# A fourth picked column in the attention passes of a graph network, with a VectorE reorder and one copy moved to ScalarE

### Which function is being tuned?

```python
def _gat(x, edge_index, W, att_s, att_d, bias, heads, ch, neg_slope):
    h = (x @ W.T).reshape(n, heads, ch)
    a_s, a_d = (h * att_s[None]).sum(-1), (h * att_d[None]).sum(-1)
    src, dst = (edge_index[0], edge_index[1])
    logits = jax.nn.leaky_relu(a_s[src] + a_d[dst], neg_slope)
    m = jax.ops.segment_max(logits, dst, num_segments=n)
    ex = jnp.exp(logits - m[dst])
    denom = jax.ops.segment_sum(ex, dst, num_segments=n)
    alpha = ex / (denom[dst] + 1e-16)
    out = jax.ops.segment_sum(alpha[:, :, None] * h[src], dst, num_segments=n)
    return out.reshape(n, heads * ch) + bias
...
# edge MLP: v = relu([x[src], x[dst], edge_attr] @ W1 + b1) @ W2 + b2, segment_max over dst
```

### Which lines change?

In the attention passes 4 columns are picked instead of 3 (`SA = 4`), so that GpSimd gathers 12. The selectors, keys and digit planes become 512 wide instead of 384, there are four digit buffers instead of two, and the picks use three PSUM banks in turn instead of two. The third bank comes free because the destination's term is no longer spread over partitions by four TensorE products (`ad_sel`): it is loaded broadcast, by eight DMAs of 16 partitions each, and the scan reads it and the restart row where they lie. On VectorE the first pick's reduce moves between u and the maximum with the sloped u; the one-element copy of the running maximum moves from VectorE to ScalarE. ScalarE's order is one-hots 0 to 2, restart row, one-hot 3, six of the seven squares, the sloped copy, the seventh square. The MLP pass still picks 3.

```diff
+SA = 4
...
             def load_gat(layer, v, b):
...
-                need(eng, E["pad"], n - 1)
+                need(eng, E["adf"], n - 1)
...
-                eng.dma_start(ad[b][0:NQ, 0:cols(v), :].rearrange("q e h -> q (e h)"), quarters(aux, v)).then_inc(E[f"ld{b}"], 16)
...
+                for q in range(NQ):
+                    for h in range(2):
...
+                        p0 = q * F + h * F // 2
+                        eng.dma_start(ad[b][p0:p0 + F // 2, 0:c, :].rearrange("p e h -> p (e h)"), row.partition_broadcast(F // 2)).then_inc(E[f"ld{b}"], 16)
...
-                for j in range(SEL, count):
+                for j in range(SA if pass_ < 3 else SEL, count):
...
+            def pick(layer, x, k, c):
+                m = (k * SA + c) % (NB * SA)
+                if layer < 3:
+                    to, back = (1 if m == 0 else (m - 1) % 3), {0: 2, 1: 4, 2: 2, 3: 4}.get(m, 3)
+                else:
+                    to, back = (k + c) % 2, 2
...
                 def front(i, k):
...
-                    restart_row(b, c).then_inc(E["pr"], 1)
-                    need(eng, E["adf"], n)
-                    for h in range(2):
-                        last = eng.matmul(p_ad[:, 0:c], ad_sel[:, h, :], view(ad[b], h, [[2, c]], parts=NQ), start=(h == 0), stop=(h == 1))
-                    last.then_inc(E["pad"], 1)
+                    restart_row(b, cols(i, k)).then_inc(E["pr"], 1)
...
                     for k in range(NB):
                         source(i - (k == 0), (k - 1) % NB)
-                        pick(layer, i * NB + k, k % 2, 2)
+                        pick(layer, i * NB + k, k, SA - 1)
                         front(i, k)
                         first_picks(i if k + 1 < NB else i + 1, (k + 1) % NB)
...
                 def sloped(i, k):
...
+                    need(eng, E["mb"], n)
+                    need(eng, E["tm"], n - 1)
+                    copy(mb[b][:, 0:1], mb[1 - b][:, e:e + 1]).then_inc(E["mbc"], 1)
...
                     exps(i, k)
-                    if ahead:
-                        one_hots(i, k)
-                    refill(i if k + 1 < NB else i + 1, (k + 1) % NB)
-                    if ahead:
+                    if left > 3:
+                        for c in range(SA - 1):
+                            one_hot(layer, v + 3, c)
+                    if left > 1:
+                        refill(i if k + 1 < NB else i + 1, (k + 1) % NB)
+                    if left > 2:
                         restart(i if k + 2 < NB else i + 1, (k + 2) % NB)
+                    if left > 3:
+                        one_hot(layer, v + 3, SA - 1)
+                    if left > 4:
+                        squares(layer, v + NB, k % 2, range(NN - 1))
+                    if left > 1:
+                        sloped(i if k + 1 < NB else i + 1, (k + 1) % NB)
+                    if left > 4:
+                        squares(layer, v + NB, k % 2, range(NN - 1, NN))
                     ends_in(i, k)
-                    sloped(i if k + 1 < NB else i + 1, (k + 1) % NB)
...
-                    v_.tensor_tensor_scan(adf[b][:, 0:c], r_sb[b][:, 0:c], p_ad[:, 0:c], adf[1 - b][:, e - 1:e], ALU.min, ALU.max).then_inc(E["adf"], 1)
+                    v_.tensor_tensor_scan(adf[b][:, 0:c], p_r[b][:, 0:c], view(ad[b], 0, [[2, c]]), adf[1 - b][:, e - 1:e], ALU.min, ALU.max).then_inc(E["adf"], 1)
...
                     v_.tensor_tensor(xw[:, 0, 0:c], adf[b][:, 0:c], p_as[:, 0:c], ALU.add).then_inc(E["u"], 1)
-                    e = before(i, k)
-                    v_.tensor_copy(mb[b][:, 0:1], mb[1 - b][:, e:e + 1]).then_inc(E["mbc"], 1)
+                    v = i * NB + k
+                    if type(v) is not int or v + 2 < NC:
+                        picked(i if k + 2 < NB else i + 1, (k + 2) % NB, 0)
                     need(eng, E["u2"], n + 1)
                     v_.tensor_tensor(xw[:, 0, 0:c], u_sb[:, 0:c], xw[:, 0, 0:c], ALU.max).then_inc(E["lm"], 1)
...
+                    if left > 2:
+                        for c in range(1, SA - 1):
+                            picked(j, m, c)
                     sums(i, k)
-                    if ahead:
-                        picked(j, m, 2)
+                    if left > 2:
+                        picked(j, m, SA - 1)
```

More of the change, by code:

```diff
@@ L56, with nth @@
 SEL = 3
+SA = 4
 FT = F * TN
 FAR = float(2 ** 118)
-NKEY = NC * SEL
+NKEY = NC * SA
 def first(v):
     return min(v, NF) * L + sum(TAILS[:max(0, v - NF)])
+def nth(layer, x, c):
+    return x * SA + (layer * NC * SA + c) if layer < 3 else x * SEL + (3 * NC * SA + c)
 def need(eng, sem, value):
@@ L145, in build @@
         same_head = [sb(f"same_head{h}", [P, P]) for h in (1, 2)]
-        ad_sel = sb("ad_sel", [NQ, 2, P])
         w_node = [sb(f"w_node{l}", [P, 4, ROW]) for l in range(3)]
@@ L211, in build @@
         assert SEL * F <= P and P + 2 * SEL * SQ <= L
-        S0 = NT * F + NN * SEL * P // 2
+        S0 = NT * F + NN * SA * P // 2
         far = nodebuf[:, NT * F:S0].bitcast(bf16).rearrange("p (b k) -> p b k", b=NN)
-        kb = [nodebuf[:, S0 + k * SEL * P:S0 + (k + 1) * SEL * P] for k in range(2)]
-        ms = [nodebuf[0:3, S0 + 2 * SEL * P + k * SEL * P // 2:S0 + 2 * SEL * P + (k + 1) * SEL * P // 2].bitcast(bf16) for k in range(2)]
-        assert S0 + 3 * SEL * P <= 2 * TU * L
+        S1 = S0 + 2 * SA * P
+        kb = [nodebuf[:, S0 + k * SA * P:S0 + (k + 1) * SA * P] for k in range(2)]
+        ms = [nodebuf[0:3, S1 + k * SA * P // 2:S1 + (k + 1) * SA * P // 2].bitcast(bf16) for k in range(NB)]
+        assert S1 + NB * SA * P // 2 <= 2 * TU * L and NKEY <= 2 * L
         src_key = view(ad[0], 0, [[1, NKEY]]).bitcast(i32)
@@ L263, in build @@
         p_t, p_n = bank[0], bank[1:5]
-        p_sel = bank[4:6]
+        p_sel = [bank[4], bank[5], bank[2]]
         p_start, p_next = bank[5][:, 0:NT], bank[5][0:P - 1, P:P + 2]
@@ L415, in load_gat @@
                 n = layer * NC + v
-                need(eng, E["pad"], n - 1)
+                need(eng, E["adf"], n - 1)
                 tick(eng, "tickl")
-                eng.dma_start(ad[b][0:NQ, 0:cols(v), :].rearrange("q e h -> q (e h)"), quarters(aux, v)).then_inc(E[f"ld{b}"], 16)
-                load_r(v, b, E[f"ld{b}"])
[L421 to L425, removed]
+                c = cols(v)
@@ new lines, in load_gat @@
+                at, rest = (v, NF) if not isinstance(v, int) or v < NF else (NQ * first(v), 1)
+                for q in range(NQ):
+                    for h in range(2):
+                        if rest == 1:
+                            row = bass.AP(tensor=aux.tensor, offset=(at + q * c) * 2 + h, ap=[[1, 2 * c]])
+                        else:
+                            rows = bass.AP(tensor=aux.tensor, offset=q * L * 2 + h, ap=[[NQ * L * 2, NF], [1, 2 * L]])
+                            row = rows[v, :] if isinstance(v, int) else rows[bass.ds(v, 1), :].rearrange("v k -> (v k)")
+                        p0 = q * F + h * F // 2
+                        eng.dma_start(ad[b][p0:p0 + F // 2, 0:c, :].rearrange("p e h -> p (e h)"), row.partition_broadcast(F // 2)).then_inc(E[f"ld{b}"], 16)
@@ L426, in load_sel @@
+                load_r(v, b, E[f"ld{b}"])
+            def load_sel(layer, x, k):
+                n, w = layer * NC + x, (SA if layer < 3 else SEL) * P
+                row, planes = (keys[x, 0:w], digit[:, x * SA * P:x * SA * P + w]) if isinstance(x, int) else \
+                    (keys[bass.ds(x, 1), 0:w].rearrange("v k -> (v k)"),
+                     digit.rearrange("r (v k) -> r v k", v=NC)[:, bass.ds(x, 1), 0:w].rearrange("r v k -> r (v k)"))
                 need(eng, E["far"], n - 1)
@@ L427, in load_sel @@
                 tick(eng, "tickl")
-                eng.dma_start(kb[b], row.partition_broadcast(P)).then_inc(E[f"lk{b}"], 16)
-                need(eng, E["sel"], n * SEL - SEL)
+                eng.dma_start(kb[k % 2][:, 0:w], row.partition_broadcast(P)).then_inc(E[f"lk{k % 2}"], 16)
+                need(eng, E["sel"], nth(layer, x - (NB - 1), 0))
                 tick(eng, "tickl")
-                eng.dma_start(ms[b], planes).then_inc(E[f"lk{b}"], 16)
+                eng.dma_start(ms[k][:, 0:w], planes).then_inc(E[f"lk{k % 2}"], 16)
@@ L484, in node @@
                     eng.dma_start(h_all, table.rearrange("(p t) c -> p (t c)", t=NT)).then_inc(E["href"], 16)
-                for x in range(3):
-                    load_sel(step, x, x % 2)
+                for x in range(NB if step < 3 else 3):
+                    load_sel(step, x, x)
                 for u in range(NN):
@@ L501, in steps @@
                         load_gat(layer, v + 2, k % 2)
-                    if not isinstance(v, int) or v + 3 < NC:
-                        load_sel(layer, v + 3, (k + 3) % 2)
+                    if not isinstance(v, int) or v + NB < NC:
+                        load_sel(layer, v + NB, k)
                 def fill_x(i):
@@ L535, in _ @@
             for v in range(2, NB):
```

(138 more changed lines are left out.)

25 lines of the change are left out of this document (10 added, 15 removed), and 2 rows, old and new, of the table E.

### Where does the old version spend its time?

The page is one execution under the profiler, slowest core; times in us unless marked ns, Lnnn a source line. Parts: engine busy times, 40 slices in busy tenths (PEclk is TensorE's granted clock), DMA queues, the critical chain, the costliest instruction groups (busy, mean ns, idle before and its releaser), DMA issues.

```text
span 13860.9 us, 171036 instructions
## 1 busy us (share of the span) xinstructions
PE 11764.5 (85%) x42302; PEld 8108.7 (59%) x42302; DVE 11135.4 (80%) x14344; ACT 7006.0 (51%) x12615; POOL 10386.8 (75%) x10978
## 2 busy tenths in 40 slices
PE   3999999996599999999659999999966999999995
PEld 2666666664366666666436666666644666666663
DVE  6988888887588888888758888888875777777777
ACT  4555555554355555555435555555544544544542
POOL 6777777776777777777677777777767777777777
PEclk6988888887688888888778888888878999999997
DMA  2222222222111111111111111111112333333332
GB/s 88 82 80 79 77 78 79 76 79 64 32 44 46 44 44 45 45 44 46 36 33 44 46 44 44 45 45 44 46 41 85 103 104 103 102 104 104 102 104 67
DMA packets 696758, 908.35 MB, mean 66 GB/s; under 512 B 230550, under 2 KB 471100, under 8 KB 696044
## 3 DMA queue, kind: packets, MB, share of 16 engines
q1 hardware_dynamic: 231996, 457.29, 10.2%
q0 software_dynamic: 351504, 224.57, 9.0%
q10 hardware_dynamic: 113184, 225.69, 4.5%
HBM read 555.56 MB, written 351.12 MB: 65 GB/s over the span
## 4 chain that ended last, share of the span: by engine, by line
POOL 71%; issue 25%; DVE 3%; PE 1%; POOLq 0%; ACT 0%; DMA 0%; SPq 0%; DVEq 0%; ACTq 0%
POOL g L656 65%; POOL nodebuf L617 3%; POOL aux L626 2%; POOL auxx L626 1%; PE bank L757 1%; DVE x_nm L1190 0%; DVE g L1440 0%; DVE d_b L1487 0%; DVE mb L1476 0%; DVE dm_t L1494 0%; DVE o_sb L1497 0%; DVE adf L1460 0%; DVE xw L1489 0%; DVE h_sb L1450 0%; DVE xw L1473 0%
## 5 line engine op out<-in xcount | busy, mean ns | idle before, releaser
L656 POOL DMA_INDIRECT g<-table,idx x7611 | 7194.5, 945 | 2338.1 <-issue 2318.1
L757 PE MATMUL bank<-tab,oh 128*128 128x448 f32 x24696 | 6357.8, 416 | 0.0
L757 PEld LDWEIGHTS bank<-tab,oh 128*128 128x128 f32 x24696 | 5213.1, 217 | 1104.7 <-issue 652.3
L656 POOL DMA_INDIRECT g<-tablex,idx x2537 | 2398.1, 945 | 773.4 <-issue 773.4
L975 ACT ACTIVATE nodebuf<-nodebuf,key_at 128x384 bf16<-128x384 f32 x5488 | 2863.3, 602 | 30.7 <-DMA nodebuf<-digit 5.5
L757 PE MATMUL bank<-tab,oh_x 128*128 128x448 f32 x8232 | 1837.2, 374 | 0.0
L983 ACT ACTIVATE oh<-nodebuf 128x896 fp32r<-128x896 bf16 x1764 | 1614.7, 947 | 82.3 <-PE bank L757 19.1
L757 PEld LDWEIGHTS bank<-tab,oh_x 128*128 128x128 f32 x8232 | 1502.2, 188 | 229.7 <-issue 117.7
L1007 ACT ACTIVATE xw<-xw 128x512 f32<-128x512 f32 (+1 forms) x588 | 341.3, 580 | 2390.0 <-DVE xw L1480 2390.0
L783 PE MATMUL bank<-h_sb,w_as 128*128 128x512 f32 x1176 | 738.5, 714 | 657.2 <-DVE h_sb L1450 655.8
L1450 DVE STREAM_TRANSPOSE h_sb<-g 128x512 f32<-128x512 f32 (+1 forms) x588 | 623.2, 1060 | 832.8 <-DMA g<-table,idx 832.6
(11 more groups left out here) (262 smaller groups left out, 12783.1 us busy)
## 6 DMA issues: line engine op xcount, KB each, us to landing
state<-o_sb ACTq DMA_DIRECT2D x582, 288.0 KB, 2.9
nodebuf<-keys SPq DMA_DIRECT2D x784, 192.0 KB
g<-table,idx POOLq DMA_INDIRECT x7611, 2.3
auxx<-wide SPq DMA_DIRECT2D x97, 1056.0 KB
xd_in<-auxx SPq DMA_DIRECT2D x194, 512.0 KB
xe_t<-in_edge_attr SPq DMA_DIRECT2D x196, 256.0 KB
vmax<-o_sb ACTq DMA_DIRECT2D x194, 256.0 KB
g<-tablex,idx POOLq DMA_INDIRECT x2537, 2.4
```

What stands on the lines that cost most here:

```text
L656: eng.indirect_dma_start(o, None, t[:, :], bass.IndirectOffsetOnAxis(ap=idx[k][:, j:j + 1], axis=0)).then_inc(e_g[k][j // (W // 2)], 16)
L757: last = eng.matmul(o, hot[:, b, at], tab[:, a, b, :], start=False, stop=(b == NN - 1 and a == 1))
```

### How long did it take before?

| what | us |
|---|---|
| median of 3 runs | 13,865.59 (13,864.9 to 13,865.78) |
| the profiled execution, its time and its span | 13,862.75, 13,860.9 |
| TensorE, matmul, busy | 11,764.5 (85%) |
| VectorE busy | 11,135.4 (80%) |
| GpSimd busy | 10,386.8 (75%) |
| ScalarE busy | 7,006.0 (51%) |
| gathers of the attention passes on GpSimd (L656) | 7,194.5 busy, 2,338.1 idle before them (issue) |
| chain that ended last | GpSimd 71%, issue 25%, VectorE 3%, TensorE 1% |

### Did it help?

Run time went down by 1.6%.

The kernel after the change takes 13,644.05 us (median of 8 runs, 13,642.47 to 13,646.49) beside 13,865.29 us before it in the same series: ratio 0.984, 95% interval 0.9829 to 0.9851, 221 us less. The profiled execution took 13,640.4 us with a span of 13,638.7.

A forecast was written before the change was run, and what follows sets the result against it. With one gather fewer, a loop across engines was to bound the attention chunk: pieces summing to 15.95 us, about 16.03 with low-clock picks, so 0.22 x 588 = 130 us less, MLP pass unchanged: 13,735 us, range 13,490 to 13,990.

The forecast's parts named there:

- a loop across engines: Attention passes: a loop through TensorE, ScalarE and VectorE sets the chunk once a gather is gone, at 15.95 us.
- The loop's sum: Attention chunk: durations from transpose round to last subtraction add to 15.95 us, 0.3 us under the kernel before.
- transpose to the restart copy's end: First piece of the loop: transpose, source product, fourth pick, restart row, its ScalarE copy; 6.7 us without a 0.38 us wait.
- maximum to the last subtraction's end: Last piece of the loop, on VectorE in the attention passes: 4.0 us.
- low-clock picks: TensorE picks at low clock in the attention loop, expected to raise the chunk from 15.95 to about 16.03 us.
- TensorE's own work: TensorE's busy time per attention chunk with the added pick and without ad_sel products: put at 15.3 to 15.8 us.
- A denser TensorE should be granted more: Attention passes: more TensorE work raises its granted clock above 0.88, hence 15.3 to 15.8 us per chunk.
- The strongest counter-case: Attention passes: TensorE keeps its 0.88 clock, 16.6 us per chunk, about 14,070 us; slower by over 0.2% given chance 0.25.

### Why was the prediction right?

It said 13,735 us with a range of 13,490 to 13,990, and faster; measured was 13,644 us, 221 us less than before, where about 130 us less had been forecast. The mechanism, a loop across engines that takes over from the gathers, was right; the gain was put too small.

**Main cause.** The fourth picked column takes one gather of 1.25 us from each chunk, so 13 gathers (16.25 us) no longer set the chunk. Of the 1.25 us only 0.50 is realised, 15.75 us per chunk, because a loop across engines ends last instead: VectorE's transpose of the gathered rows, TensorE's source product with them, fourth pick and restart row, ScalarE's restart copy, fourth one-hot, six squares, one-element and sloped copies, then VectorE from the maximum to the next chunk's transpose. (The sloped copy is the one that ScalarE makes of u for the leaky relu; the squares are ScalarE's preparation of one-hots for a later chunk.) With one of the six squares moved behind the sloped copy the chunk fell to 15.13 us and the kernel to 13,293 us; with the seventh moved ahead the kernel took 14,392 us. Both directions show that the loop holds the chunk, since every engine executes the same instructions in all three and only their order on ScalarE differs.

**The loop's sum.** The prediction added the same pieces from the trace before to 15.95 us. Piece by piece they came as forecast: transpose to the restart copy's end 6.63 us (6.7 predicted), one-hot 0.98 (0.95), six squares 3.69 (3.7), sloped copy 0.61 (0.6), maximum to the last subtraction's end 4.00 (4.0). The one-element copy, 0.09 us, was not in the sum, though the change puts it there. But the pieces overlap: the one-hot starts 0.10 us before the restart copy ends, and the next transpose 0.08 us before the subtraction ends. From start to start the round measured 15.82 us in one chunk and 15.75 on average.

**The mis-sized terms.** The loop's sum was thus 0.20 us per chunk too long, 118 us in 588 chunks. The prediction then went on to 16.03 us for low-clock picks, another 47 us. None came: the granted clock was 1.00 through the attention passes, where it had been 0.88. With both put right the steady gain is 0.50 x 588 = 294 us instead of 130. The other way went some 73 us that were not in the sum. The first attention pass gained 49 us where the others gained 88 and 85: before the change the chunks of its head had taken 14.9 to 15.4 us and not 16.25, and its first chunk grew by 12 us. In the other two passes the first chunk grew by 4 us, and a pass's last chunks are no shorter than before. That the forecast came within 91 us is in part luck, since these errors have opposite signs.

TensorE's own work was mis-sized too, without harm to the result: 15.3 to 15.8 us per chunk were predicted, 14.5 were measured at a granted clock of 1.00. The kernel with chunks of 15.13 us would not have been possible at the predicted figure.

**The clock.** "A denser TensorE should be granted more" was an argument in the prediction. With everything of the change but the fourth column, TensorE idles 3.8 us per chunk and is granted 0.85; with it, it idles 1.1 us and is granted 1.00. Idle time is not the whole of it: the kernel before idled 1.4 us per chunk and was granted 0.88, and with a seventh square in the loop it was 1.7 us and 0.96. The kernel before also ran four products of 4 rows that spread the destination's term (ad_sel), 1.96 us per chunk; whether they held its clock down was not tested. The Trainium skill, page "TensorE: Matmul & The Clock Gate", section "Part 1: The HAM clock gate", says that the gate has two states, half and full rate, and that recent activity of the engine decides which. The trace agrees on the two states: a source product took 1.12 us after the change, at a granted clock of 1.00, and 2.07 us with three columns in a stretch at 0.50.

**What the prediction did not see: the other parts of the change are no gain by themselves.** With three picked columns and all else changed the kernel took 14,381 us, 3.8% slower than before, since the new ScalarE order puts six squares ahead of the sloped copy, and the idle TensorE then lowers its clock inside the same loop (8.43 us instead of 6.03 from transpose to restart copy). That kernel with only three squares ahead took 13,854 us, equal to the kernel before, with the same loads and a clock as low (0.86 beside 0.85); so ScalarE's order was what hurt, and not the eight broadcast loads.

- The first pick's reduce between u and the maximum is needed, but not to fill VectorE's wait. Put back behind the destination scan, the kernel took 15,107 us: four picks share three banks, and TensorE waits up to 6.03 us for that reduce.
- The one-element copy on ScalarE costs time. Back on VectorE, which waits 0.93 us per chunk, the kernel took 13,582 us: ScalarE's 0.09 us per chunk is in the loop. The measured difference, 62 us by the medians and 47 by the ratios to the kernel before, fits 0.09 x 588 = 53.

**The strongest counter-case**, a clock that stays at 0.88 with 16.6 us per chunk and 14,070 us, did not occur with four columns. It was no empty case: 0.6 us more in the loop (all seven squares ahead) widened TensorE's idle from 1.19 to 1.79 us, brought a pick of 4.67 us instead of 3.10 into the loop (49 of 117 chunks took 1.5 us longer than the rest), and cost 750 us instead of the 350 that the square alone accounts for.

### What carries over to other kernels?

When a bound engine is relieved, trace the loop that crosses engines from one instruction back to itself in the next round and add the steps from start to start (adding durations counts overlaps twice). Where that sum is longer than the work of every single engine, as here (15.8 us beside 15.0, 14.7 and 14.5), it is the new time. Then ask of every instruction in an engine's fixed order that stands ahead of a step of the loop whether it could stand behind it: one square moved was worth 0.6 us per chunk (351 us), more than the whole change gained (221 us). A reduce that empties a PSUM bank has two places in the schedule, VectorE's and the bank's; look for who needs the bank before moving it.

### What did the runs show of the hardware?

- The clock turns a small delay into a large one. TensorE's idle time per chunk and the granted clock in the second attention pass, of the kernels without the four products that spread the destination's term (ad_sel): 0.5 us and 1.00 (five squares ahead of the sloped copy), 1.1 us and 1.00 (the change), 1.7 us and 0.96 (seven squares ahead), 2.7 us and 0.92 (the first pick's reduce put back, chunks of 18.2 us), 3.0 us and 0.86 (three picked columns, three squares ahead), 3.8 us and 0.85 (three picked columns, six squares ahead). The kernel before does not fit that order, with 1.4 us and 0.88; why is not shown.
- Slow matmuls fall right behind the idle time, where the loop waits for them: 4.67 us (seven squares ahead) and 4.35 us (three columns) instead of 3.10 for a pick, and with three columns 2.07 instead of 1.12 us for a source product.
- Work added to TensorE, one pick per chunk, came with a kernel 5% shorter (13,644 us beside 14,381 with three columns). The gather that the pick saves does not explain it: 13 gathers take 16.25 us, and the chunk with three columns took 17.1.
- Eight loads of 64 KB per chunk in place of one of 16 KB, with keys of 256 KB instead of 192, raised the traffic of the attention window from 45 to 81 GB/s and cost nothing that can be seen: the gather stayed at 944 to 945 ns. The kernel with the eight loads, three columns and three squares ahead (76 GB/s) took 13,854 us beside 13,849 before.
